# Attention and routed experts on one core: 128-row expert tiles taken in pairs, the last 48 gated columns of two tiles in one transpose and two 64-row products

**Profiler page.** How to read it: one execution, slowest core, us unless ns; L and a number is a source line. 1 busy time by engine, 2 the same in 40 slices (tenths; PEclk the granted TensorE clock), 3 DMA queues, 4 the chain that set the end, 5 groups by cost and what they waited for, 6 DMA issues and landing times.

```text
span 642.2 us, 15606 instructions
## 1 busy us (share of the span) xinstructions
PE 577.5 (90%) x3719; PEld 404.7 (63%) x3720; DVE 330.2 (51%) x1148; ACT 342.6 (53%) x770; POOL 371.9 (58%) x490
## 2 busy tenths in 40 slices
PE   3789999999998688699999999999999999999960
PEld 2436666666665343587777777777777777777740
DVE  4667777777777545363344434444444444434410
ACT  4687777777777566213444444444444444444430
POOL 6225766666667726550566656666566656656662
PEclk9999999999999959889999999999999999999995
DMA  3445656666666628433656566666566556563206
GB/s 108 128 135 173 214 207 207 212 210 214 208 220 228 230 83 269 170 126 99 103 101 112 99 103 107 105 104 106 102 105 107 99 97 112 101 106 77 62 2 131
DMA packets 76906, 88.03 MB, mean 137 GB/s; under 512 B 19280, under 2 KB 67152, under 8 KB 76624
## 3 DMA queue, kind: packets, MB, share of 16 engines
q1 hardware_dynamic: 53520, 57.27, 30.2%
q0 software_dynamic: 23360, 30.46, 25.1%
HBM read 47.81 MB, written 46.14 MB: 146 GB/s over the span
## 4 chain that ended last, share of the span: by engine, by line
PE 82%; ACT 4%; DMA 3%; DVE 3%; issue 3%; POOL 2%; SPq 0%; POOLq 0%; DVEq 0%; ACTq 0%
PE ps L717 24%; PE ps L795 9%; PE ps L793 9%; PE ps L740 7%; PE ps L705 5%; PE ps L785 5%; PE ps L949 4%; PE ps L749 3%; PE ps L869 3%; PE ps L695 3%; PE ps L829 3%; PE ps L864 2%; PE ps L836 2%; ACT pr_or_xT_sg L572 2%; PE ps L913 1%
## 5 line engine op out<-in xcount | busy, mean ns | idle before, releaser
L717 PE MATMUL ps<-wgu_s,pr_or_xT_sg 128*128 x512 | 172.7, 460 | 0.0
L487 POOL DMA_INDIRECT out<-qT_or_xg_yy,ixa x64 | 99.5, 1554 | 80.1 <-issue 31.9
L487 POOL DMA_INDIRECT acc<-qT_or_xg_yy,ixa x64 | 99.4, 1553 | 63.0 <-ACT qT_or_xg_yy L661 24.3
L1035 DVE TENSOR_TENSOR at_n2T_or_h<-pr_or_xT_sg,ps 128x176 f32<-128x176 f32 x128 | 43.2, 338 | 145.8 <-ACT pr_or_xT_sg L553 145.8
L717 PEld LDWEIGHTS ps<-wgu_s,pr_or_xT_sg 128*128 128x128 f32 x512 | 87.3, 190 | 27.0
L1116 DVE TENSOR_REDUCE nm<-ps 128x4 f32<-128x512 f32 x128 | 87.3, 685 | 33.1 <-PE ps L829 32.6
L661 ACT ACTIVATE qT_or_xg_yy<-ps,wj 128x256 f32<-128x256 f32 x128 | 60.8, 475 | 70.9 <-PE ps L795 70.9
L553 ACT ACTIVATE pr_or_xT_sg<-ps 128x176 f32<-128x176 f32 x128 | 40.7, 318 | 102.8 <-PE ps L717 102.8
L572 ACT ACTIVATE pr_or_xT_sg<-ps 128x512 f32<-128x512 f32 x128 | 74.9, 597 | 33.9 <-PE ps L869 33.0
L793 PE MATMUL ps<-wdn_s,n_rem_or_hT 128*128 x256 | 76.1, 379 | 0.0
L795 PE MATMUL ps<-wdn_s,n_rem_or_hT 128*128 x256 | 76.1, 379 | 0.0
(11 more groups left out here) (158 smaller groups left out, 876.9 us busy)
## 6 DMA issues: line engine op xcount, KB each, us to landing
qT_or_xg_yy<-slot_rows SPq DMA_DIRECT2D x128, 146.0 KB
wgu_s<-wgu SPq DMA_DIRECT2D x16, 704.0 KB
wdn_s<-wdn SPq DMA_DIRECT2D x32, 256.0 KB
slot_rows<-ones SPq DMA_DIRECT2D x32, 128.0 KB
xq<-x SPq DMA_DIRECT2D x16, 128.0 KB, 3.5
xr<-x SPq DMA_DIRECT2D x16, 128.0 KB, 2.1
out<-x SPq DMA_DIRECT2D x16, 128.0 KB, 1.7
n_transposed<-at_n2T_or_h SPq DMA_DIRECT2D x16, 128.0 KB
```

What stands on the lines that cost most here:

```text
L487: g.indirect_dma_start(acc_d[r % 2], bass.IndirectOffsetOnAxis(ap=ixa[:, r:r + 1], axis=0), yy[:, r % 4, :], None, bounds_check=T - 1, oob ...
L717: last = t.matmul(ps[:, GB + w, 0:GU], x[:, c * P:(c + 1) * P], wgu_s[:, bass.ds(e, 1), c, :].rearrange("p a f -> p (a f)"), start=(c == 0 ...
```

**Timings so far.**

- measured, median of 3 runs: 642.33 us (642.15 to 648.52)
- profiled execution, its own time: 644.07 us
- its span in the trace: 642.2 us
- TensorE busy, whole span: 577.5 us (90%)
- stretch 295 to 620 us (325 us; 128 tiles): TensorE 322.33 us busy, granted clock 1.00
- the other engines there: VectorE 134.91, ScalarE 145.86, GpSimd 194.21 us busy
- DMA there: busy share 0.56, 98 GB/s
- per tile, on VectorE: `wj` copy 154 ns after 0.22 us of issue, `ixa` product 159 ns
- per tile, on GpSimd: one indirect DMA, 1,554 ns
- mean of one TensorE instruction: gate/up 460 ns, down 379 ns, transpose 276 ns

**Computes.**

```python
    topk_w, topk_idx = jax.lax.top_k(scores, TOP_K)          # TOP_K = 6
    ...
    g = jnp.einsum('ecd,edf->ecf', xe, w_gate)
    u = jnp.einsum('ecd,edf->ecf', xe, w_up)
    ye = jnp.einsum('ecf,efd->ecd', jax.nn.silu(g) * u, w_down)
    y_tok = ye[flat_idx, safe_pos] * vmask
    y = jnp.sum(y_tok.reshape(T, TOP_K, D) * topk_w[..., None], axis=1)
    sh = jax.nn.silu(x2d @ ws_gate) * (x2d @ ws_up) @ ws_down
    return y + sh
```

**Patch.** Two tiles make one iteration of a loop of 64. TensorE transposes h of pair q+1, then x of pair q+3, does gate/up of pair q+2 and down of pair q. The gated product is written so that the last 48 columns of both tiles stand in one block of 128 columns, 64 for each tile with zeros behind the 48: three transposes of h for a pair instead of four. Down begins with two 64-row products, on rows 0 to 63 for the first tile and 64 to 127 for the second, into two PSUM banks; two 128-row products follow. The 48 rows of down weights are stored in both halves of the partitions, and VectorE copies those of the second tile's expert, 64 partitions of 256 columns, into a fixed place for each pair. Copies of x and of the transposed h are one instruction for a pair. Loads are issued two at a time, into two sets of two buffers, and `take_rows` of pair q+2 (two tiles and the weight copy) stands in iteration q between the gated products of the pair's two tiles. SiLU and scaling stay one instruction for a tile. Pair q's first and second tile use the two accumulators as before.

The diff, cut; the functions before are shown above, and removed lines of them are left out.

```diff
@@ -98,9 +100,11 @@
         xq = sb("xq", [P, 2, D])
         xr = sb("xr", [P, 2, D])
+        wends = [xq[:, 0, :], xq[:, 1, :], xr[:, 0, :], xr[:, 1, :]]
         cb = sb("cb", [P, 2, KV * DH])
-        hT = sb("n1_rem_or_hT", [P, 2, D])
-        n1, rem = [hT[:, i, :].rearrange("p (h d) -> p h d", d=DH) for i in range(2)]
+        nr = sb("n1_rem_or_sg", [P, 2, D])
+        n1, rem = [nr[:, i, :].rearrange("p (h d) -> p h d", d=DH) for i in range(2)]
+        sg = nr[:, :, 0:FF]
         krem = sb("krem", [P, KV, DH])
         qs = sb("qs", [P, HEADS, KPAD], BF16)
         ks = sb("ks", [P, KV, KPAD], BF16)
...
@@ -182,7 +188,7 @@
         TA, TB, TY, LB = 0, 2, 4, 6
-        XB, GB, HB, YB = 0, 2, 4, 6
+        XB, HB, GB, YB = 0, 1, 2, 4
...
@@ -330,17 +334,19 @@
                 sp.wait_ge(sig["ysh_ready"], s + 1)
                 sp.dma_start(acc_d[1][s * P:(s + 1) * P, :], yy[:, q, :]).then_inc(ys_st[q], 16)
...
+            def load_pair(q, r):
+                if not isinstance(q, int) or q >= 2:
+                    sp.wait_ge(sig["x_tr"], q - 1)
+                    sp.wait_ge(sig["wj_ready"], 2 * q - 2)
+                    sp.wait_ge(sig["ixa_ready"], 2 * q - 2)
+                for w in range(2):
+                    t = 2 * (r % 2) + w
+                    row_at = nc.values_load(rtab[0:1, bass.ds(2 * q + w, 1)], engines=(mybir.EngineType.SP,), min_val=0,
+                                            max_val=(NEXP - 1) * REGION + CAP,
+                                            skip_runtime_bounds_check_because="a region's start and a minimum with its size")
+                    sp.dma_start(xg[:, t, :], xe_d.rearrange("e p c -> (e p) c")[bass.ds(row_at, P), 0:XCOLS]
+                                 ).then_inc(g_in[t], 16)
             for s in range(EARLY, B - 2):
...
@@ -545,11 +551,11 @@
                     act.wait_ge(ys_st[q], 16)
                 a.activation(yy[:, q, :], ps[:, TY + s % 2, 0:D], ACT.Copy, scale=0.5).then_inc(sig["ysh_ready"], 1)
...
+            def silu(q, w):
+                act.wait_ge(sig["gu"], 2 * q + w + 1)
+                if not isinstance(q, int) or q > 0:
+                    act.wait_ge(sig["h_ready"], 3 * q)
                 a.activation(sg[:, w, :], ps[:, GB + w, 0:FF], ACT.Silu).then_inc(sig["sg_ready"], 1)
             def step(b, h, u):
...
@@ -647,37 +653,41 @@
                 late_tanh(s)
                 late_y(s - 1)
             late_y(B - 1)
...
+            def result(q, m, r):
+                act.wait_ge(sig["dn"], q + 1)
+                for w in range(2):
+                    t = 2 * (r % 2) + w
+                    act.wait_ge(sig["wj_ready"], 2 * q + w + 1)
+                    if not isinstance(q, int) or q >= 2:
+                        act.wait_ge(y_st[t], 32 * m + 16 * (r // 2))
+                    else:
+                        act.wait_ge(ys_st[t], 32 if t < 2 else 16)
+                    a.activation(yy[:, t, :], ps[:, YB + t, 0:D], ACT.Copy,
+                                 scale=wj[:, 2 * r + w:2 * r + w + 1]).then_inc(sig["y_ready"], 1)
+            def turn(q, m, r):
+                act.wait_ge(sig["h_tr"], q + 1)
+                if not isinstance(q, int) or q >= 2:
+                    act.wait_ge(sig["dn"], q - 1)
+                a.activation(hT[:, r % 2, :], ps[:, HB, 0:3 * P], ACT.Copy).then_inc(sig["hT_ready"], 1)
+            def pair(q, m, r):
+                n1_, n2_ = later(q, m, r, 1), later(q, m, r, 2)
                 if n1_:
                     turn(*n1_)
                 if n2_:
...
+                    silu(n2_[0], 0)
+                    silu(n2_[0], 1)
+                result(q, m, r)
+            for q in range(2):
+                silu(q, 0)
+                silu(q, 1)
...
@@ -697,27 +707,29 @@
                 last.then_inc(sig["q_tr"], 1)
...
+            def rows_in(q, m, r):
+                for w in range(2):
+                    pe.wait_ge(g_in[2 * (r % 2) + w], 32 * m + 16 * (r // 2 + 1))
+            def x_transposes(q, m, r):
+                for w in range(2):
+                    for c in range(2):
+                        last = t.transpose(ps[:, XB, w * D + c * P:w * D + (c + 1) * P],
+                                           xg[:, 2 * (r % 2) + w, c * P:(c + 1) * P], idf[:, :])
                 last.then_inc(sig["x_tr"], 1)
...
+            def experts_of(q):
+                return [nc.values_load(etab[0:1, bass.ds(2 * q + w, 1)], engines=(mybir.EngineType.PE,), min_val=0,
+                                       max_val=NEXP - 1, skip_runtime_bounds_check_because="a sum of 31 comparisons")
+                        for w in range(2)]
+            def gate_up(q, m, r, e):
+                for w in range(2):
+                    for c in range(2):
+                        last = t.matmul(ps[:, GB + w, 0:GU], xT[:, r % 2, w * D + c * P:w * D + (c + 1) * P],
+                                        wgu_s[:, bass.ds(e[w], 1), c, :].rearrange("p a f -> p (a f)"),
+                                        start=(c == 0), stop=(c == 1))
+                    last.then_inc(sig["gu"], 1)
             def count_all():
...
@@ -778,41 +790,44 @@
                 shared_down(s, TY + s % 2, hss[s % 2])
...
+            def h_transposes(q, m, r):
+                for j in range(3):
+                    last = t.transpose(ps[:, HB, j * P:(j + 1) * P], hp[:, j * P:(j + 1) * P], idf[:, :])
                 last.then_inc(sig["h_tr"], 1)
...
+            def down(q, m, r, e):
+                t.matmul(ps[:, YB + 2 * (r % 2), 0:D], hT[0:HALF, r % 2, 2 * P:3 * P],
+                         wdn1_s[0:HALF, bass.ds(e[0], 1), :].rearrange("p a f -> p (a f)"), start=True, stop=False)
+                t.matmul(ps[:, YB + 2 * (r % 2) + 1, 0:D], hT[HALF:P, r % 2, 2 * P:3 * P], wends[r][HALF:P, :],
+                         start=True, stop=False)
+                for w in range(2):
+                    last = t.matmul(ps[:, YB + 2 * (r % 2) + w, 0:D], hT[:, r % 2, w * P:(w + 1) * P],
+                                    wdn0_s[:, bass.ds(e[w], 1), :].rearrange("p a f -> p (a f)"), start=False, stop=True)
+                last.then_inc(sig["dn"], 1)
             expert = {}
...
+            def pair(q, m, r):
+                n1_, n2_, n3_ = [later(q, m, r, k) for k in (1, 2, 3)]
                 if r == 0:
...
+                    expert[0], expert[1] = experts_of(q), experts_of(n1_[0])
                 if n2_:
...
+                    expert[2] = experts_of(n2_[0])
                     pe.wait_ge(sig["xT_ready"], n2_[0] + 1)
...
+                pe.wait_ge(sig["hT_ready"], q + 1)
+                pe.wait_ge(sig["wd_ready"], q + 1)
                 if n3_:
                     rows_in(*n3_)
...
                 if n1_:
...
+                    pe.wait_ge(sig["h_ready"], 3 * n1_[0] + 3)
+                    h_transposes(*n1_)
+                if n3_:
+                    x_transposes(*n3_)
                 if n2_:
                     gate_up(*n2_, expert[2])
...
+                down(q, m, r, expert[0])
                 expert[0], expert[1] = expert[1], expert.get(2)
             def key_scores(b, kv, o):
...
@@ -986,24 +1006,30 @@
             v.memset(mm[:, :, :], 0.0)
             v.memset(rb[:, :, :], 0.0).then_inc(sig["const_dve"], 1)
...
+            def x_copy(q, m, r):
+                dve.wait_ge(sig["x_tr"], q + 1)
+                if not isinstance(q, int) or q >= 2:
+                    dve.wait_ge(sig["gu"], 2 * q - 2)
+                v.tensor_copy(xT[:, r % 2, :], ps[:, XB, :]).then_inc(sig["xT_ready"], 1)
+            def take_rows(q, m, r):
+                for w in range(2):
+                    t, j = 2 * (r % 2) + w, 2 * r + w
+                    e = nc.values_load(etab[0:1, bass.ds(2 * q + w, 1)], engines=(mybir.EngineType.DVE,), min_val=0,
+                                       max_val=NEXP - 1, skip_runtime_bounds_check_because="a sum of 31 comparisons")
+                    if not isinstance(q, int) or q >= 4:
+                        dve.wait_ge(sig["y_ready"], 2 * q + w - 7)
+                    v.tensor_copy(wj[:, j:j + 1], xg[:, t, bass.ds(WCOL + e, 1)]).then_inc(sig["wj_ready"], 1)
+                    if not isinstance(q, int) or q >= 4:
+                        dve.wait_ge(y_st[t], 32 * m + 16 * (r // 2) - 16)
+                    v.tensor_tensor(ixa[:, j:j + 1], xg[:, t, ICOL:ICOL + 1].bitcast(U32), gone[:, bass.ds(2 * q + w, 1)],
+                                    ALU.bitwise_or).then_inc(sig["ixa_ready"], 1)
+                if not isinstance(q, int) or q >= 4:
+                    dve.wait_ge(sig["dn"], q - 3)
+                v.tensor_copy(wends[r][HALF:P, :], wdn1_s[HALF:P, bass.ds(e, 1), :].rearrange("p a f -> p (a f)")
+                              ).then_inc(sig["wd_ready"], 1)
             def shared_h(s, bank, hs):
...
@@ -1027,12 +1053,18 @@
                 shared_h(s, TA + w, hss[w])
                 shared_h2(s, TB + w, hss[w])
...
+            def gated(q, w):
```

(142 more changed lines are left out.)

3 lines of the change are left out of this document (removed).

**Effect.** Change in run time: +41.4%.

The changed kernel took 912.64 us (907.09 to 919.86 in 4 runs), the kernel before 645.42 us beside it (642.15 to 650.54): a ratio of 1.414, 95% interval 1.398 to 1.430. Medians and ranges here count all runs, while a ratio leaves out the runs of a kernel that took over 1.5% longer than its shortest. The forecast was 825 us, with a range to 885. The direction and the place were right, the size was not.

A forecast was written before the change was run, and what follows sets the result against it. The prediction took the row loads to bind, in a closed ring passed once a pair: 7.9 us against 5.0 before. Over 64 pairs that is 186 us more, less some 5, so about 825 us, range 775 to 885.

The forecast's parts named there:

- one closed ring: Release, load, transposes and gate/up, passed once a pair: 7.8 us, 7.9 with a small wake-up, against 5.0 for two tiles before.
- the second tile's chain: Second tile's work, said with down of pair q to fit inside the ring's waits; no time of its own in the sum.
- seven transposes: TensorE's three h and four x transposes at the head of the ring, 0.77 us.
- gate/up of the first tile: TensorE's gate/up products for a pair's first tile, inside the ring, 1.18 us.
- its end to the gated product: From the end of the first tile's gate/up to the gated product, 0.72 us.
- gated product and `take_rows`, two tiles: First gated product about 0.3 us, then take_rows of two tiles, 2 x 0.53 us; 1.36 in the table.
- last index to the first load: From the last index to the issue of the pair's first load, 0.62 us.
- first load to the second: Issue of the second load 0.82 us after the first, as four span 2.79.
- landing, and TensorE's start: Rows land 2.3 us after issue, plus a small wake-up; 2.40 us in the table.
- a half sentence as a danger: Waits of 3 to 4 us for each pair could lower TensorE's clock, which lengthens the ring further; no size given.
- The possible gain: TensorE's shorter work, up to 0.5 us a pair, 34 us in all, if nothing else bound.
- the likeness of products on column groups: 64-row products in down may overlap as f32 products on column groups do, eight instructions in 1.06 us.

**Why the prediction was right in direction and cause, and too low in size.**

**The main cause was named.** The change made the kernel 267 us longer because two sets of two row buffers leave less than one iteration between the release of a buffer and its next use: release, load, transposes and gate/up follow each other in one closed ring, passed once a pair. The prediction said that the loads would bind: rows of a pair come into the buffers of the pair two before, whose `take_rows` stands behind that pair's gate/up, one iteration before TensorE needs the new rows. The trace of the changed kernel shows this ring as its chain of waits, and TensorE waits 3.2 us for rows in every pair of 9.5 us. With eight row buffers instead of four and all else as changed, the kernel took 666.7 us instead of 912.6: 246 of the 267 us that the change cost came of this ring, with the lower clock that its waits brought. With four buffers and `take_rows` moved to the head of VectorE's iteration it took 701.2 us, which says the same by another edit.

**The rest of the cost, some 21 to 23 us, was a second chain that the prediction held to be hidden.** It said that the second tile's chain, from gate/up to the gated product, fits inside the ring's waits, which was so as long as the ring lasted. Once the ring was gone, TensorE's weight loads waited 0.7 us a pair for the last gated product (12.5 us in 18 pairs), as `take_rows` and the copy of down weights, 1.9 us, stand between the gated products of the two tiles. With both moved behind the gated products as well, the kernel took 639.9 us, and its pairs followed each other after 4.9 us instead of 5.3. The order of VectorE's work and the number of buffers thus cost 273 us (912.6 against 639.9). That the regrouping of TensorE's work by itself saves time is likely, but small: 639.9 us (631.0 to 642.9 in four runs) stands against 644.1 (640.6 to 648.6) for the kernel before, a ratio of 0.985 (0.975 to 0.996) that rests on two of the four runs, and 0.994 by the medians of all.

**The step that failed is the length of one round of the ring: 7.9 us forecast, 10.0 in the round of the trace that was read out, 9.5 on the mean from 400 to 800 us.** The forecast took TensorE's part of it at 2.4 GHz, and most of it ran at 1.2. Term by term, forecast and traced:

| | forecast, us | after, us | with TensorE kept busy, us |
|---|---|---|---|
| seven transposes | 0.77 | 1.60 | 0.98 |
| gate/up of the first tile | 1.18 | 2.27 | 1.20 |
| its end to the gated product | 0.72 | 0.45 | 0.46 |
| gated product and `take_rows`, two tiles | 1.36 | 1.74 | 1.73 |
| last index to the first load | 0.62 | 0.58 | 0.59 |
| first load to the second | 0.82 | 0.91 | 0.90 |
| landing, and TensorE's start | 2.40 | 2.46 | 2.60 |
| sum | 7.87 | 10.01 | 8.46 |

The two terms on TensorE are 1.92 us over, but their borders differ: the chain of waits counts some 0.2 us until the first results within the transposes, the forecast counted it behind gate/up, where 0.72 became 0.45. The first three terms together were 2.67 us in the forecast, 4.32 in this round, and 2.64 with TensorE kept busy. So their size was right for the full clock, and 1.65 of the 2.14 us are the lower one. They were taken from rows at 2.4 GHz. In the changed kernel TensorE stands still about 3 us in each pair; in most pairs the granted clock then goes to 0.50, that is 1.2 GHz, during the transposes or just behind them and for most of gate/up, which are inside the ring, and is back at 1.00 for the down products and the wait, where nobody gains by it. Each gate/up instruction took 595 ns on the mean instead of 460. The prediction had this in a half sentence as a danger and left it out of the sum. That it belongs there is shown by a kernel with twelve unused products behind each pair's down: the clock stays at 1.00 and the time falls from 912.6 to 866.5 us (one run). The changed kernel's own trace shows it too: of 56 rounds, 12 with a granted clock of 0.98 or more took 8.3 to 8.9 us, and 44 with 0.81 to 0.84 took 9.0 to 10.5, 1.3 us more on the mean. So at least 46 of the 88 us that the forecast was short were the clock, and some 59 by an estimate from these rounds (44 times 1.33 us). (The Trainium skill, "TensorE: Matmul & The Clock Gate", section "HAM oscillation — how this bites in real kernels", describes a kernel in which a DMA wait within each iteration makes the next one start at half rate, "Every single K-tile"; this trace agrees in part: behind a wait of 3.09 us the clock was still full for the transposes and 0.50 in the gate/up that followed, and 12 of the 56 rounds stayed at the full clock.)

**A smaller term: `take_rows` (VectorE's copy of weights and indices that releases the rows) was sized by rows with a shorter gap.** Before, 0.22 us of issue stood in front of each copy of a tile's weights (`wj`). The chain after shows a register load of 0.30 us for each tile in VectorE's sequencer, and gaps of 0.35 and 0.48 us ahead of the two copies. That is 0.38 us a round, 24 us over 64 pairs, which the kernel with TensorE kept busy shows alike. The loads themselves were read well: from the last index to the transposes, 3.84 us forecast, 3.95 measured.

**The possible gain was read too high.** The prediction gave up to 0.5 us a pair for TensorE's shorter work, of which 0.11 for the transpose and the rest for two 64-row products side by side, by the likeness of products on column groups. The two products do start together, but the pair takes 0.63 us and not 0.43, and there is another 0.10 at the change from gate/up: the down stage of a pair takes 1.70 us in the kernel that took 639.9 us, against 1.73 before. The reason is the change between 128-row and 64-row products, some 0.2 us each time and twice in a pair, which takes back what the side by side gives. In all a pair is 4.83 us of TensorE work instead of 4.98, 0.15 us, or 10 us over 64 pairs. Had each 64-row product been followed by its own 128-row product, the kernel would have lost: with eight buffers that kernel took 687.6 us against 666.7. This gave no error in the forecast, as the ring hid it.

**What to carry to other kernels.**

When tiles are grouped, count anew, in iterations, how long before its use each buffer is released: four buffers are more than three tiles of lead for single tiles and less than one iteration for pairs. Walk the ring with durations, and where it makes TensorE wait some microseconds in each round, take the TensorE terms inside it at both clock levels and put the slower into the range at least. Work that VectorE does between two halves of a chain that TensorE waits for (here 1.9 us of index and weight copies) belongs behind both.

**What the hardware did that I had not expected.**

A change between 128-row and 64-row f32 products costs about 0.2 us (an estimate from starts): where the two kinds alternate, each product of two instructions takes 0.63 us instead of 0.43, and the weight loader is idle for 0.33 us before each change, so the next weights aren't loaded under the running product. Two neighbouring 64-row products on opposite halves do run together, 0.63 us for both. But that pays for two changes, into the group and out of it, so grouping gains next to nothing at two to a group: 1.70 us for the down stage against 1.73. (The Trainium skill, "TensorEngine Tiling (Array Packing)", section "Key Properties", says that "Changing tiling mode (not just tile) drains the TensorE"; the traces agree, with these numbers.)

Added TensorE work made a kernel faster: 24 more instructions in every pair, 912.6 to 866.5 us, in the one run that was made.
